# The store of B and C behind gate tile 2 instead of gate tile 4 in the queue of loads

## The chip, the cores and the metric

The kernel runs on all 8 cores of one Trainium2 chip. Each core computes one of the 8 sequences of a batch with the same program and the same weights; no data passes between the cores. The metric is the device time in microseconds of the slowest core.

## What is computed

A decoder layer in three parts, each added to the residual `x` (112 tokens of 1024 channels for each core, fp32). What matters here is the first part, a selective state space layer (cut):

```python
proj = layernorm(x) @ W_in.T                     # 2 * 2048 channels
x, gate = proj[..., :D_IN], proj[..., D_IN:]
x = silu(causal_conv4(x))
ts, B, C = split(x @ W_x.T, 64, 16, 16)          # each normalised to unit mean square
dt = softplus(ts @ W_dt.T + b_dt)
state = state * exp(dt * A) + (dt * x) * B       # scan over 112 steps, 2048 x 16 states
y = sum over n of state * C                      # 16 states to one channel
y = (y + x * D) * silu(gate)
out = y @ W_out.T
```

Then follow an attention to 375 context rows and a router with 64 experts, whose parts are not touched by the change.

## The kernel before

The 2048 channels are 16 tiles of 128. All of the order is written out by hand, engine by engine, and semaphores join the engines.

**Loads.** The weights come through a ring of 11 slots of 512 KB (`wr`, `SLOTS`). `USES` numbers them: n = 0 to 15 are the x tiles of W_in, n = 16 to 31 the gate tiles 0 to 15, n = 32 to 47 the tiles of W_out. SP issues them in this order (`load_tile`, L294); load n waits until tile n - 11 is used (`w_used`). Other transfers are put behind given numbers in the same loop. Behind load n == `BC_AT` stands the group for B and C:

```python
if n == BC_AT:
    sp.wait_ge(bc_ready, 1)
    sp.dma_start(bc_rows, bc[R:SSM, :]).then_inc(bc_stored, 16)
    sp.wait_ge(bc_stored, 16)
    load_states(1, CHUNK, NU).then_inc(c1_in, 16)
    load_states(0, NU, NS).then_inc(b2_in, 16)
    load_states(1, NU, NS).then_inc(c2_in, 16)
```

The 32 rows of B and C (14 KB) are stored to DRAM (L314) and loaded back, broadcast to all 128 partitions (L298): states 4 to 7 of C (224 KB), states 8 to 15 of B (448 KB) and of C (448 KB). The first states (B 0 to 7, C 0 to 3) are broadcast by TensorE instead (`broadcast`, L621). SP can do nothing else while it waits for `bc_ready` or `bc_stored`.

**Scan.** There are 32 units of 8 states (`UNITS`), in which VectorE multiplies B by the input (`drive`, L850; eight of them GpSimd, L376) and scans (`scan`, L861), ScalarE computes the decays exp(dt * A) (L490), GpSimd multiplies the states by C (L389) and TensorE sums them by transposing into PSUM (`sum_states`, L568). The second unit of a pair of tiles needs the later states of B and C.

**Around the change.** TensorE computes gate tiles between these (`gate_tile`, L585; `weights` waits for the load's semaphore `w_in`). A table places halves of gate tiles at quarter steps: `GATE_PE = {0: [4, 5], 0.25: [6, 7], 0.75: [8], 2: [9, 10, 11], ...}`, two halves to a tile, so gate tile 2 stands at step 0, gate tile 3 at 0.25, the first half of gate tile 4 at 0.75. The step sizes (`dt_tiles`, L613) of tiles 2 and 3 stand at 0.25 ahead of gate tile 3; gate tile 4 waits for them to be read (`dt_ready`), since it writes the same PSUM bank. The first sums of states stand at step 1. ScalarE's `gate_exp(0)` (L457) at step 2.25 waits until gate tiles 0 to 3 are used; ScalarE's and VectorE's queues are in order, so the decays behind it wait too.

Of the kernel before, what the change touches and what calls it, by code (L numbers as in the profile page):

```python
# [67 lines left out]
DT_PARTS = [(0, 2), (2, 4), (4, 8), (8, 12), (12, 16)]  # L68


BC_AT = 20


WARM_UP = 12
# [27 lines left out]
def decoder_layer(nc, x, ctx, ctx_t, w_in, w_out, w_x, w_dt, consts, means, w_router, b_router, e_bias, out):  # L102
    bc_rows = nc.dram_tensor("bc_rows", (2 * NS, L), F32, kind="Internal").ap()
    kmean_row = nc.dram_tensor("kmean_row", (SK,), F32, kind="Internal").ap()
    with ExitStack() as stack:
# [182 lines left out]
        def _(sp):  # L288
# [13 lines left out]
            for n in range(len(USES)):  # L302
# [5 lines left out]
                if n == NI - 1:  # L308
                    sp.dma_start(mean_w[:, :], means).then_inc(mean_in, 16)
                    sp.dma_start(wdt[0:R, :], w_dt[0:R, :]).then_inc(wdt_in, 16)  # L310
                    sp.dma_start(wdt[R:R + 1, :], w_dt[R:R + 1, :]).then_inc(wdt_in, 16)
                if n == BC_AT:
                    sp.wait_ge(bc_ready, 1)
# [690 lines left out]
```

## Time and profile before

| | us |
|---|---|
| device time, median of 3 runs | 186.49 |
| lowest and highest of them | 185.94, 188.68 |
| device time of the profiled execution | 185.47 |
| its span, slowest core (core 2) | 183.4 |
| spans of the other cores | 177.6 to 183.1 (core 5: 183.0, core 6: 183.1) |
| busy: PE, DVE, ACT, POOL | 162.6, 129.8, 111.2, 98.0 |
| granted TensorE clock, mean of core 2 | 0.958 |

The span runs from the first to the last instruction of the slowest core; the device time is 2.1 us longer. Busy TensorE time is modelled and overlaps with weight loads, so its 89% don't say that TensorE is at its peak. PE is TensorE, DVE VectorE, ACT ScalarE, POOL GpSimd, SP the engine that issues the loads; L and a number is the line of the kernel. In fp32 a matmul is two instructions in the trace, so the 8 matmuls of a gate tile are x16.

### The profile page before, as it was taken

The page shows a single profiled execution, that of the slowest core. Times are in us where ns is not written, and L with a number is a line of the kernel's source. Part 1 is how long each engine was busy: PE and PEld are TensorE (multiplying, and loading weights), DVE is VectorE, ACT ScalarE, POOL GpSimd, SP SyncE. Part 2 cuts the span into 40 slices and gives each one's busy share as a digit, 9 for nine tenths or more (in the row PEclk, how much of TensorE's full clock was granted, in tenths as well). Part 3 has the DMA queues.
Part 4 walks back from the last instruction along what each step waited for, and adds up shares of the span by engine and source line. Part 5 has one row for each costly group of instructions (what it writes and reads, how often), then busy time and mean ns, then how long its engine had stood idle before and what let it go on. Part 6 is the DMA issues. An engine that isn't in the chain of part 4 may idle for free.

```text
span 183.4 us, 3113 instructions; the slowest of 8 cores (177.6 to 183.4 us)
## 1 busy us (share of the span) xinstructions
PE 162.6 (89%) x1090; PEld 133.9 (73%) x1090; DVE 129.8 (71%) x182; ACT 111.2 (61%) x382; POOL 98.0 (53%) x64
## 2 busy tenths in 40 slices
PE   6799999995993899984999988799998999899982
PEld 6699999994992899983999875654756366356771
DVE  1536455343485997899939999999999994514664
ACT  2245424134496978998759998999897861122140
POOL 1000220202054897749897999888999774950000
PEclk9999999999998589998589999999999999999997
DMA  4899999999039999999999794677000003000003
GB/s 100 276 302 316 323 353 339 241 197 377 27 113 156 330 345 322 295 251 212 202 225 222 236 354 186 216 238 211 37 2 0 0 0 42 4 0 0 0 0 100
DMA packets 9950, 32.79 MB, mean 179 GB/s; under 512 B 1480, under 2 KB 2536, under 8 KB 9743
## 3 DMA queue, kind: packets, MB, share of 16 engines
q1 hardware_dynamic: 9808, 32.49, 61.5%
q8 instruction: 8, 0.13, 0.3%
q10 hardware_dynamic: 128, 0.11, 0.2%
q14 instruction: 6, 0.05, 0.1%
HBM read 32.13 MB, written 0.47 MB: 178 GB/s over the span
## 4 chain that ended last, share of the span: by engine, by line
PE 34%; DMA 19%; DVE 18%; ACT 13%; issue 9%; POOL 5%; SPq 0%; DVEq 0%; ACTq 0%; POOLq 0%
DMA wr<-w_in 11%; DVE h L861 9%; PE shared L585 8%; ACT decay L490 8%; PE decay L585 7%; PE y L568 5%; PE shared L662 4%; DVE drv L850 4%; DMA bc_all<-bc_rows 3%; PE decay L737 3%; POOL h L389 3%; DMA rows<-x 2%; POOL drv L376 2%; PE decay L568 2%; DMA bc_rows<-bc 2%
## 5 line engine op out<-in xcount | busy, mean ns | idle before, releaser
L389 POOL TENSOR_TENSOR h<-h,bc_all 128x896 f32<-128x896 f32 x31 | 64.3, 2093 | 13.4 <-DVE h L861 11.2
L861 DVE TENSOR_TENSOR_SCAN h<-decay,drv 128x896 f32<-128x896 f32 x31 | 62.3, 2014 | 3.8 <-ACT decay L490 3.4
L490 ACT ACTIVATE decay<-decay,a_neg 128x111 f32<-128x111 f32 x220 | 57.2, 345 | 3.3 <-DVE h L861 3.3
L585 PE MATMUL shared<-xnT,wr 128*128 128x112 f32 x256 | 35.7, 299 | 5.6 <-DVE dt L826 3.8
L585 PEld LDWEIGHTS shared<-xnT,wr 128*128 128x128 f32 x256 | 34.1, 215 | 6.2 <-DVE dt L826 4.0
L568 PEld LDWEIGHTS y<-ident,h 128*112 128x112 f32 x240 | 27.5, 137 | 6.8 <-POOL h L389 4.0
L568 PE MATMUL y<-ident,h 128*112 128x128 f32 x240 | 31.2, 278 | 1.4 <-POOL h L389 1.3
L662 PE MATMUL shared<-wr,v 128*112 128x512 f32 x64 | 30.6, 594 | 1.4 <-DVE sg L831 1.4
L585 PE MATMUL decay<-xnT,wr 128*128 128x112 f32 x256 | 29.8, 276 | 0.1
L585 PEld LDWEIGHTS decay<-xnT,wr 128*128 128x128 f32 x256 | 29.1, 192 | 0.4 <-DVE xs L802 0.2
L850 DVE TENSOR_TENSOR drv<-u,bc_all 128x896 f32<-128x896 f32 x24 | 25.7, 1070 | 3.1 <-DMA bc_all<-bc_rows 2.4
L802 DVE SCALAR_TENSOR_TENSOR xs<-decay,cst,xs 128x111 f32<-128x111 f32 (+2 forms) x48 | 15.9, 332 | 16.2 <-ACT xs L429 15.1
L348 POOL TENSOR_TENSOR xd<-xs,cst 128x448 f32<-128x448 f32 x4 | 3.7, 932 | 38.6 <-ACT xs L425 38.6
L429 ACT ACTIVATE xs<-decay,cst 128x112 f32<-128x112 f32 x16 | 7.1, 443 | 20.4 <-PE decay L585 20.4
L376 POOL TENSOR_TENSOR drv<-u_pool,bc_all 128x896 f32<-128x896 f32 x8 | 16.8, 2101 | 0.2 <-POOL u_pool L362 0.2
L662 PEld LDWEIGHTS shared<-wr,v 128*112 128x112 f32 x64 | 10.0, 177 | 8.4 <-issue 6.7
L490 ACT ACTIVATE decay<-dt,a_neg 128x111 f32<-128x111 f32 x36 | 11.6, 364 | 0.0
L362 POOL TENSOR_TENSOR u_pool<-dt,xs 128x448 f32<-128x448 f32 (+1 forms) x5 | 4.8, 952 | 9.5 <-DVE dt L826 9.5
L399 POOL TENSOR_TENSOR kT<-kT,kmean_all 128x375 f32<-128x375 f32 x8 | 8.4, 1084 | 2.5 <-DMA kmean_all<-kmean_row 2.5
L413 ACT COPY xnT<-decay 128x448 f32<-128x448 f32 (+1 forms) x4 | 1.9, 485 | 11.6 <-PE decay L568 11.6
L680 PE MATMUL y<-ident 128*128 128x128 f32 x34 | 6.8, 384 | 1.6 <-POOL ident L341 1.6
L680 PEld LDWEIGHTS y<-ident 128*128 128x128 f32 x34 | 6.4, 290 | 1.6 <-POOL ident L341 1.6
(133 smaller groups left out, 150.6 us busy)
## 6 DMA issues: line engine op xcount, KB each, us to landing
wr<-w_in SPq DMA_DIRECT2D x32, 512.0 KB, 14.3
wr<-w_out SPq DMA_DIRECT2D x16, 512.0 KB, 15.5
kv<-ctx SPq DMA_DIRECT2D x1, 1500.0 KB
kT<-ctx_t SPq DMA_DIRECT2D x1, 1500.0 KB, 37.8
bc_all<-bc_rows SPq DMA_DIRECT2D x2, 448.0 KB, 7.1
wx<-w_x SPq DMA_DIRECT2D x1, 768.0 KB, 17.6
wdt<-w_dt SPq DMA_DIRECT2D x1, 512.0 KB
rows<-x SPq DMA_DIRECT2D x4, 112.0 KB, 4.1
```

The source lines that it names most:

```text
L376: pool.tensor_tensor(drv[:, q % DRIVES, :, :], by_tile(q, u_pool[:, tile // GT % 2, :, :]), by_state(q, 0), ALU.mult).then_inc(pool_drive, 1)
L389: pool.tensor_tensor(hc, hc, by_state(q, 1), ALU.mult).then_inc(hc_done, 1)
L399: pool.tensor_tensor(keys, keys, kmean_all[:, :].rearrange("q (p c) -> q c p", p=SC), ALU.add).then_inc(kT_centred, 1)
L429: act.activation(xs[:, i, :], XB[i % 4][:, 0:L], ACT.Identity, bias=cb[:, i:i + 1], scale=cw[:, i, KC - 1:KC]).then_inc(conv_started, 1)
L490: ins = act.activation(decay[q % DECAYS][:, r, 1:L], src, ACT.Exp, scale=a_neg[:, tile, n0 + r:n0 + r + 1])
L568: return pe.matmul(o, lhsT=i, rhs=ident[0:k, 0:k], start=start, stop=stop, is_transpose=True)
L585: last = pe.matmul(o, lhsT=w[:, k * P:(k + 1) * P], rhs=xnT[:, k, :], start=(k == 0), stop=(k == NK - 1))
L662: last = pe.matmul(OUT[k][0:L, :], lhsT=v[:, t, :], rhs=w[:, k * HALF:(k + 1) * HALF], start=(t == 0), stop=(t == NI - 1))
L680: pe.matmul(o[:, 0:P], lhsT=ident[:, :], rhs=ident[:, :], start=True, stop=True)
L802: dve.scalar_tensor_tensor(xs[:, i, back:L], XB[i % 4][:, 0:L - back], cw[:, i, KC - 1 - back:KC - back], xs[:, i, back:L], ALU.mult, ALU. ...
L850: dve.tensor_tensor(drv[:, q % DRIVES, :, :], by_tile(q, u), by_state(q, 0), ALU.mult).then_inc(drive_done, 1)
L861: dve.tensor_tensor_scan(o, D[q % DECAYS][:, 0:RUNS * L], drv[:, q % DRIVES, :, :].rearrange("p r t -> p (r t)"), 0.0, ALU.mult, ALU.add). ...
```

## The change

The group for B and C stands behind load 18 (gate tile 2) and no longer behind load 20 (gate tile 4):

```diff
-BC_AT = 20
+BC_AT = 18
```

On SP the loads of gate tiles 3 and 4 move behind the store and the three broadcasts. The names are those of the issues' tiles; a row with x5 is five issues in a row:

```order
 L310 DMA wdt<-w_dt 64x2048
 L311 DMA wdt<-w_dt 1x2048
-L294 DMA wr<-w_in 128x1024 [waits w_used] x5
+L294 DMA wr<-w_in 128x1024 [waits w_used] x3
 L314 DMA bc_rows<-bc 32x112 [waits bc_ready]
 L298 DMA bc_all<-bc_rows 128x448 [waits bc_stored]
 L298 DMA bc_all<-bc_rows 128x896 x2
-L294 DMA wr<-w_in 128x1024 [waits w_used] x11
+L294 DMA wr<-w_in 128x1024 [waits w_used] x13
```

Five loads (gate tiles 0 to 4) stood ahead of the store and three do now; eleven (gate tiles 5 to 15) stood behind and thirteen do now. Nothing moves on the other engines. On TensorE the place in question reads, before and after the change alike (w_in7, w_in8 and w_in9 are the semaphores of gate tiles 2, 3 and 4):

```order
69 L585 MATMUL shared1<-xnT,wr 128x112 [waits w_in7]
70 L585 MATMUL shared1<-xnT,wr 128x112 x7
71 L613 MATMUL shared0<-ts,wdt 128x112 [waits c0_copied]
72 L613 MATMUL shared0<-ts,wdt 128x112
73 L585 MATMUL shared1<-xnT,wr 128x112 [waits w_in8]
74 L585 MATMUL shared1<-xnT,wr 128x112 x7
75 L585 MATMUL shared0<-xnT,wr 128x112 [waits w_in9,dt_ready]
76 L585 MATMUL shared0<-xnT,wr 128x112 x3
77 L568 MATMUL y<-ident,xd 112x128 [waits xd_ready]
78 L568 MATMUL y<-ident,xd 112x128
```

The waits for w_in8 and w_in9 are now for loads that SP issues behind the broadcasts; the instructions stay where they were.

## Rows read from the trace of the kernel before

**Rows 1.** The page, part 4: the chain that ended last, shares by engine.
```profile
PE 34%; DMA 19%; DVE 18%; ACT 13%; issue 9%; POOL 5%; SPq 0%; DVEq 0%; ACTq 0%; POOLq 0%
```

**Rows 2.** SP's issues in time (start, us, line, tiles, count), and its wait.
```profile
21.93 6.83 SPq L294 DMA_DIRECT2D wr<-w_in  x5
47.40 0.33 SPq L314 DMA_DIRECT2D bc_rows<-bc  x1
52.07 14.14 SPq L294 DMA_DIRECT2D wr<-w_in  x11
...
SPq L314 <- DVE bc L820: 18.6, 1, 18.6
```

**Rows 3.** Issues to landing (last number, us), windows at 27.5, 51.6 and 52.0.
```profile
wr<-w_in SPq DMA_DIRECT2D x1, 512.0 KB, 20.4
...
bc_all<-bc_rows SPq DMA_DIRECT2D x1, 448.0 KB, 8.5
...
wr<-w_in SPq DMA_DIRECT2D x1, 512.0 KB, 9.8
```

**Rows 4.** Timeline of TensorE, core 2: start, us, instructions, idle time before.
```profile
54.02 0.61 PE L613 MATMUL shared<-ts,wdt 65*128 65x112 f32 x4
...
54.47 1.95 PE L585 MATMUL shared<-xnT,wr 128*128 128x112 f32 x16
...
60.23 2.05 PE L585 MATMUL shared<-xnT,wr 128*128 128x112 f32 x8 [3.81 <-DVE dt L826]
```

**Rows 5.** The chain in order of time, core 2: start, us, what.
```profile
51.11 5.67 DMA bc_all<-bc_rows
...
59.80 0.38 DVE dt L826
...
72.96 0.34 ACT y_t L499
...
74.32 2.03 DVE h L861
```

**Rows 6.** DMA while the store is under way: core 2 (two rows), core 0 (one).
```profile
q8 instruction: 1, 0.02, 2.5%
...
bc_rows<-bc SPq DMA_DIRECT2D x1, 14.0 KB, 3.3
...
bc_rows<-bc SPq DMA_DIRECT2D x1, 14.0 KB, 1.4
```

**Rows 7.** TensorE by window: us, busy, granted clock, DMA, GB/s; last row core 0.
```profile
58.70:65.40 6.70, 5.17 (x24) 0.50 1.01 314
62.00:65.00 3.00, 3.00 (x16) 0.50 0.99 328
86.00:92.70 6.70, 6.00 (x29) 0.50 1.03 206
...
56.50:63.00 6.50, 6.45 (x58) 1.00 0.96 325
```

**Rows 8.** Timeline of ScalarE and VectorE, core 2, behind TensorE's wait.
```profile
60.94 0.56 ACT L457 ACTIVATE gate<-shared 128x448 f32<-128x448 f32 x1
...
63.70 2.02 DVE L861 TENSOR_TENSOR_SCAN h<-decay,drv 128x896 f32<-128x896 f32 x1
...
70.70 0.62 DVE L826 SCALAR_TENSOR_TENSOR dt<-shared,soft 128x448 f32<-128x448 f32 x1 [1.09 <-ACT soft L453]
```

**Rows 9.** Core 5: gate tile 2, `gate_exp(0)`, and the landing of the load at 51.58.
```profile
53.11 3.76 PE L585 MATMUL shared<-xnT,wr 128*128 128x112 f32 x16
...
61.56 0.63 ACT L457 ACTIVATE gate<-shared 128x448 f32<-128x448 f32 x1
...
wr<-w_in SPq DMA_DIRECT2D x1, 512.0 KB, 9.9
```

**Rows 10.** Waits of TensorE in the whole run, core 2: total, times, longest.
```profile
PE shared L585 <- DMA wr<-w_in: 1.8, 1, 1.8
```

## What the change will do: the prediction

> **What bounds the kernel now.** I read the views from the whole to the place. The shares of the chain that ended last come first [rows 1]: no engine holds more than 34%, and 19% of the span is waiting for transfers, so a load that comes late can move the end. Then the issues of SP's queue [rows 2]. SP issues the last five loads of gate weights (gate tiles 0 to 4) in 6.83 us from 21.93, stands until B and C are ready and issues their store at 47.40, and then issues eleven more loads of gate weights from 52.07 on. So SP does nothing for almost 19 us while it waits for `bc_ready`. The times to landing [rows 3] say when each of these arrives: gate tile 4, issued at about 27.5, lands 20.4 us later at 47.9; after the store come the broadcasts of B, which the chain has landed at 56.8 [rows 5], and C (8.5 us from 51.6, landed at 60.1), and the first load behind them, gate tile 5, takes 9.8 us from 52.07 and lands at 61.9.
>
> The reader should now look at what TensorE does in the same stretch [rows 4]: step sizes of tiles 2 and 3 at 54.02, then at 54.47 gate tile 3 (16 instructions, two per matmul in fp32, 1.95 us), then nothing until 60.23. The chain in order of time [rows 5] says that this is the place where the kernel is bound: broadcast of B until 56.8, the second scan, the step sizes on VectorE at 59.80, and from 60.23 to 72.96 TensorE without a gap (gate tile 4, sums, gate tiles, step sizes, sums), then ScalarE's copy of y and the scan at 74.32. What is added to TensorE ahead of 72.96 is added to the end, unless it fits in the hole between 56.4 and 60.2.
>
> **The change, part by part.** Nothing is computed otherwise, and no instruction of the four compute engines moves. Two loads, 512 KB each, go from ahead of the store to behind the three broadcasts.
>
> *What it removes.* The loads of gate tiles 3 and 4 leave the stretch before 47.9. Can the store go earlier? No: SP issues it when `bc_ready` comes at 47.40, and gate tiles 3 and 4 had been issued by 28.8 (21.93 + 6.83). The gain left over is what of gate tile 4 is still moving while the store starts, 47.9 - 47.4 = 0.5 us at most. But the store's round trip is not made of that: on this core it takes 3.3 us, on core 0 only 1.4, and in the 3.3 us there is one packet of the instruction queue, in the 1.4 there is none [rows 6]. That packet is fetched for the program and the change leaves it where it is. I take 0 and keep 0.5 (and, as a rival, 1.9) as bounds of a gain. The projections of the x part don't gain either, since gate tiles 3 and 4 stand behind all their loads in the queue.
>
> *What it adds, on TensorE.* In the queue, gate tile 3 takes the place that gate tile 5 had: it is issued at 52.07 and lands at 52.07 + 9.8 = 61.9, where it had been in the SBUF ahead of gate tile 4, so by 47.9. TensorE comes to it at 54.47 and now stands until 61.9. The step sizes of tiles 2 and 3 were done ahead of it and are not late, so the old wait (until 60.23) is swallowed by the new one, and 61.9 - 60.2 = 1.7 us are added. Then the 1.95 us of gate tile 3, which had lain in the hole, lie behind the wait. Gate tile 4 lands one load later, some 1.6 us (512 KB at the 328 GB/s that the queue moves then [rows 7]), at 63.5; it is needed at 61.9 + 1.95 = 63.85, so it adds nothing. Sum on TensorE: 1.7 + 1.95 = 3.6 us.
>
> *What it adds, on ScalarE.* `gate_exp(0)` waits until gate tile 3 is used. It started at 60.94, long after that had been so; now it can't start before 63.85, +2.9 us, and the decays of the fourth scan are queued behind it, so the scan that began at 63.70 [rows 8] is late by about as much. Until the step sizes at 70.70 VectorE had 1.09 us of idle time [rows 8], so through this path 2.9 - 1.1 = 1.8 us arrive. It runs beside the 3.6 of TensorE and the longer one counts: 3.6. On a core whose VectorE has no such idle time, this path is the one that decides: on core 5 gate tile 5 landed at 51.58 + 9.9 = 61.5, gate tile 3 would be done at 63.4, and its `gate_exp(0)` stood at 61.56 and was on its tight path: +1.9, at a span of 183.0 [rows 9].
>
> *The later loads.* Each stands two loads further back, 2 x 1.6 = 3.2 us, while TensorE comes to each 3.6 us later. No load after gate tile 0 was waited for before: in the whole run one wait of TensorE on a load of gate weights is listed, 1.8 us, and that is gate tile 0 at 42.9 [rows 10]. I take 0.
>
> *The clock.* After the 3.8 us of standing, the granted clock was at its lower level (1.2 of 2.4 GHz) from 58.7 to 65.4 [rows 7], of which 60.2 to 65.4 was work at half pace: the chain shows 2.05 us for the 8 instructions of gate tile 4. Core 5, at the lower level, took 3.76 us for 16 such instructions [rows 9], against 1.95 at the higher. The hole now lasts 7.4 us (54.6 to 61.9). On core 2 the price was paid already, so it may come out the same or better or worse: the low stretch can end sooner behind the new start (gaining 0.9) or later (losing up to 1.8, gate tile 3 alone at half pace). Core 0 had no low stretch behind its shorter hole [rows 7]; cores like it can now get one, and the time is that of the slowest of eight. I take +0.8 and keep -0.9 and +3.6 (gate tile 3, gate tile 4's half and the first sums all at half pace: 1.8 + 0.9 + 0.9) as bounds.
>
> The Trainium skill speaks against this change here (TensorE: Matmul & The Clock Gate, HAM oscillation): a wait for a load in front of a burst of matmuls lets the gate throttle TensorE, so that the burst behind it starts at half pace. Core 2's row after its wait agrees. By that rule every core would pay about as much as core 2 did, not one or two of them.
>
> Sum: 3.6 + 0.8 = 4.4 us. The profiled execution took 185.47 us (span 183.4 and 2.1 around it); the median of the runs shown is 186.49. I start midway, at 186.0: 190.4 us.
>
> **The rivals.**
> *A, the forecast.* TensorE's wait for gate tile 3 takes the place of the wait for the step sizes and the delay goes through to the end on the slow cores: +2.8 to +6 us, 188.8 to 192.0.
> *B, the delay is mostly hidden.* For: several cores had idle time between TensorE and VectorE; core 5 gets only +1.9 through the path through ScalarE at the full clock. Against: on core 2 the chain from 60.23 has no slack, and it is the slowest. It gives 0 to +2.8 us: 186.0 to 188.8.
> *C, the faster one: the store and the broadcasts go through quicker, because the engines are clean when they start.* For: core 0's round trip of 1.4 us against 3.3. The whole group behind it would come 1.9 us sooner (3.3 - 1.4), gate tile 3 as well, and +3.6 would shrink to +1.7, 187.7. To be neutral gate tile 3 has to be in at 60.23 - 1.95 = 58.3, 3.6 us sooner than now; from there on the waits of VectorE (2.38 us) for B would shrink with it, and the time would be 183.6. Against: what made the trips differ is a fetch of instructions, not weights.
> The skill has a rule for it (DMA: Bandwidth & Descriptors, Latency and other measured facts): the fixed cost of a transfer falls where the memory is less loaded. By it the store would be the part to gain, up to the 1.9 us that core 0 shows here. In the trace that stretch is all but empty before the change already: while the 3.3 us run, the one packet of the fetch takes a larger share of the DMA engines than the store's own packets [rows 6].
> *D, more than the forecast.* The low clock is granted for longer, and two loads more in the second half of the program make a later load late (the output weights). For: the same core had a second low stretch later, from 86.0 to 92.7 [rows 7]. Price: 3.6 + 3.6 = 7.2 us or more, 192.0 to 194.
>
> **How the numbers follow.** Chances: A 0.66, B 0.18, C 0.05, D 0.11. The predicted time is A's, 190.4. The range leaves out the lower part of B with C (about 0.1) and the upper part of D (about 0.05): 187.4 to 193.2; A's own is 188.8 to 192.0. Two per cent, about what a measurement of this kernel can tell from no change, are 3.7 us: 189.7. Slower by more: most of A (0.5) and D, 0.61. Within: the rest of A, B, and most of C, 0.37. Faster by more: 0.02.
>
> **What would show it.** In the changed profile: SP issues thirteen loads behind the broadcasts; TensorE waits for a load of gate weights at about 54.5, for 7 us on core 2 (4 to 7 on the others), and its wait for the step sizes at that place is gone; its next work is 16 and not 8 instructions, and the clock is low in it. ScalarE waits for TensorE ahead of `gate_exp(0)`. The broadcasts land at the same distance from `bc_ready` as before. It is wrong if the first load behind the broadcasts lands much sooner than 9.8 us after its issue, if `bc_ready` or the store's round trip comes sooner on all cores, or if VectorE makes up the 3.6 us between 64 and 80.

## The result and the profile after

| | before | changed |
|---|---|---|
| device time, median (lowest to highest) | 186.22 (185.68 to 188.68) | 189.49 (189.13 to 190.22) |
| ratio to before, 95% interval | | 1.019 (1.014 to 1.024) |
| profiled execution: time, span of the slowest core | 185.47, 183.4 (core 2) | 189.13, 187.1 (core 0) |

The change makes the kernel slower by 3.3 us, where 4.4 were forecast. Against the 2% named in the prediction the result is on the edge: the interval reaches over it on one side and not on the other. Two more measurements of the same kernel, beside the experiments below, gave 1.024 (1.017 to 1.031) and 1.024 (1.019 to 1.029). In some executions of any of these kernels the cores of one die run at a lower clock and the time is some per cent longer: the medians include these slow executions, the ratios leave them out, and the profiles of e7, e8 and e9 are of slow ones.

The slowest core is another one now, core 0 for core 2; the store of B and C takes 2.9 us on it (3.3 before on core 2), so the two can be laid side by side. The queue of SP in time:

```profile
21.17 2.39 SPq L294 DMA_DIRECT2D wr<-w_in  x3
46.86 0.33 SPq L314 DMA_DIRECT2D bc_rows<-bc  x1
49.75 1.28 SPq L298 DMA_DIRECT2D bc_all<-bc_rows  x3
51.07 18.77 SPq L294 DMA_DIRECT2D wr<-w_in  x13
```

The landing of the first load behind the broadcasts, issued at 51.07 (issues to landing, the last number in us):

```profile
wr<-w_in SPq DMA_DIRECT2D x1, 512.0 KB, 11.0
```

These answer to [rows 2, 3]: three loads ahead of the store and thirteen behind, and gate tile 3 lands at 51.07 + 11.0 = 62.1. What waited for whom between 46 and 75 us (total, times, longest):

```profile
PE shared L585 <- DMA wr<-w_in: 8.0, 1, 8.0
ACT gate L457 <- PE shared L585: 4.5, 1, 4.5
DVE sg L831 <- ACT gate L467: 4.3, 1, 4.3
DVE drv L850 <- DMA bc_all<-bc_rows: 3.2, 1, 3.2
```

The wait of TensorE for the step sizes, 3.8 us in [rows 4], is not in the list any more; a wait of 8.0 us for a load stands in its place, and behind it ScalarE waits for TensorE and VectorE for ScalarE. VectorE's wait for B is 3.2 us here and was 2.4 on core 2 before, so the broadcasts were not quite where they had been. Timelines of TensorE, ScalarE and VectorE there:

```profile
53.48 0.61 PE L613 MATMUL shared<-ts,wdt 65*128 65x112 f32 x4
62.10 5.42 PE L585 MATMUL shared<-xnT,wr 128*128 128x112 f32 x24 [8.00 <-DMA wr<-w_in]
...
68.44 2.83 PE L585 MATMUL shared<-xnT,wr 128*128 128x112 f32 x24
...
65.89 0.55 ACT L457 ACTIVATE gate<-shared 128x448 f32<-128x448 f32 x1 [4.53 <-PE shared L585]
...
68.64 2.02 DVE L861 TENSOR_TENSOR_SCAN h<-decay,drv 128x896 f32<-128x896 f32 x1 [0.32 <-ACT decay L490]
...
73.75 0.57 ACT L453 ACTIVATE soft<-soft 128x448 f32<-128x448 f32 x1
...
74.47 0.61 DVE L826 SCALAR_TENSOR_TENSOR dt<-shared,soft 128x448 f32<-128x448 f32 x1
```

The first row behind the wait holds gate tile 3 and the first half of gate tile 4, x24 in one: 5.42 us, against 2.83 for the 24 at the full clock at 68.44. The chain gives gate tile 3 alone, and its `x16` took twice the 1.95 us of [rows 4]:

```profile
62.10 3.77 PE shared L585 x16
```

The fourth scan begins at 68.64 where it began at 63.70 [rows 8], 4.9 us later. How much of this reaches the end is read from the scans' starts, core 2 before against core 0 changed:

| scan | 4th | 6th | 7th | 13th | 31st | span |
|---|---|---|---|---|---|---|
| before | 63.70 | 71.24 | 74.32 | 96.33 | 147.88 | 183.4 |
| changed | 68.64 | 75.00 | 77.97 | 98.74 | 150.31 | 187.1 |
| later by | 4.9 | 3.8 | 3.7 | 2.4 | 2.4 | 3.7 |

So 1.2 us are given back between the 7th and the 13th scan, and 1.3 us are lost behind the last. The first goes with the clock: TensorE's low stretch near 90 is about half as long here (91.3 to 94.6) as in [rows 7] (86.0 to 92.7), and the gate tiles in it went faster. TensorE's row there in the kernel before, the same in the changed one, and the changed one's windows (us, busy, granted clock, DMA, GB/s):

```profile
87.13 6.43 PE L585 MATMUL shared<-xnT,wr 128*128 128x112 f32 x32
```

```profile
90.59 5.37 PE L585 MATMUL shared<-xnT,wr 128*128 128x112 f32 x32
```

```profile
57.20:67.30 10.10, 5.20 (x24) 0.50 0.95 302
67.40:91.10 23.70, 20.47 (x182) 1.00 0.98 271
91.30:94.60 3.30, 3.30 (x18) 0.50 1.05 196
```

The second is the store and load of the context's mean, in the chain of the changed kernel (chain in order of time):

```profile
149.45 4.97 DMA kmean_row<-kmean
154.44 5.61 DMA kmean_all<-kmean_row
...
162.32 6.24 POOL kT L399 x6
```

No run ties that round trip to the change: GpSimd's wait for it was between 1.3 and 6.6 us over the eight cores before and between 1.6 and 6.8 after, and core 2 before had a short one (2.5). It is as uneven in the later profiles: 2.4 to 7.8 in e7 and e10, which have the order of loads of the kernel before, and 2.3 to 8.0 in the two further ones of the changed kernel. What makes it long or short was not tried, so 1.3 of the 3.7 us at the end of the table stay without a cause.

### The profile page after: what moved, and what is told of

It reads as the page before. It is cut to its first block, busy times and chain, and to the rows that moved or that the text cites. A ratio compares the mean times of both kernels' runs of the same rounds, so it can differ in the third digit from the quotient of the medians.

```text
span 187.1 us, 3113 instructions; the slowest of 8 cores (178.1 to 187.1 us)
## 1 busy us (share of the span) xinstructions
PE 161.7 (86%) x1090; PEld 131.8 (70%) x1090; DVE 130.0 (69%) x182; ACT 111.4 (60%) x382; POOL 98.0 (52%) x64
## 4 chain that ended last, share of the span: by engine, by line
DMA 26%; DVE 19%; PE 19%; ACT 14%; issue 10%; POOL 9%; SPq 1%; POOLq 1%; DVEq 0%; ACTq 0%
DMA wr<-w_in 17%; DVE h L861 9%; ACT decay L490 8%; PE decay L585 7%; PE shared L585 6%; DVE drv L850 5%; POOL kT L399 4%; DMA kmean_all<-kmean_row 3%; POOL h L389 3%; DMA kmean_row<-kmean 3%; POOL drv L376 2%; DMA rows<-x 2%; DMA bc_rows<-bc 2%; PE y L750 1%; ACT gate L461 1%
## 5 line engine op out<-in xcount | busy, mean ns | idle before, releaser
L568 PE MATMUL y<-ident,h 128*112 128x128 f32 x240 | 30.3, 273 | 1.4 <-POOL h L389 1.3
L568 PEld LDWEIGHTS y<-ident,h 128*112 128x112 f32 x240 | 26.7, 134 | 6.8 <-POOL h L389 4.0
L680 PE MATMUL y<-ident 128*128 128x128 f32 x34 | 6.3, 364 | 1.6 <-POOL ident L341 1.6
L737 PE MATMUL decay<-kT,xnT 128*112 128x375 f32 x16 | 6.4, 505 | 1.0 <-ACT xnT L413 0.6
```

What stands on the lines that cost most here:

```text
L568: return pe.matmul(o, lhsT=i, rhs=ident[0:k, 0:k], start=start, stop=stop, is_transpose=True)
L737: last = pe.matmul(SCORE[0:L, 0:SK], lhsT=xnT[:, k, :], rhs=kT[:, k, :], start=(k == 0), stop=(k == NK - 1))
```

## The experiments

For the comparison of kernels one number is read from every profile beside the time: from the issue of the store of B and C (that is `bc_ready`) to the start of the sixth scan, taken as the mean over the cores whose store took over 2.6 us, since on the others (1.4 to 1.6 us) all that follows is mostly some us sooner. A second one goes from there to the thirteenth scan, mean of all cores. Each is a difference of two rows of a core's timeline. From the 13th to the 31st scan all cores of all kernels take 51.5 to 52.7 us. The kernel before has one profile only; three of the changed kernel differ by 0.6 us in the mean of the sixth scan (27.3 to 27.9), so less than about 1 us in that column says little. The last column of e1 to e3 is not used: on their chip the granted clock was lower in further stretches ahead of the thirteenth scan, as here on core 0 of e3 (us, busy, granted clock, DMA, GB/s):

```profile
78.30:87.50 9.20, 6.68 (x51) 0.81 0.95 232
```

| kernel | ratio to before (95%) | to 6th scan (cores) | to 13th |
|---|---|---|---|
| before | 1 | 22.8 (7) | 24.5 |
| changed, profile above | 1.019 (1.014 to 1.024) | 27.6 (5) | 23.5 |
| changed again, with e6 to e8 | 1.024 (1.017 to 1.031) | 27.3 (6) | 23.6 |
| changed again, with e9 and e10 | 1.024 (1.019 to 1.029) | 27.9 (7) | 23.3 |
| e1: behind gate tile 3 | 1.014 (1.007 to 1.021) | 24.9 (7) | 24.2 |
| e2: gate tiles 3, 4 in the round trip | 1.010 (1.007 to 1.014) | 24.8 (7) | 23.4 |
| e3: 20 matmuls in the wait | 1.017 (1.012 to 1.023) | 26.6 (8) | 23.8 |
| e4: changed, gate_exp(0) later | 1.022 (1.015 to 1.029) | 27.6 (5) | 23.8 |
| e6: behind gate tile 6 | 1.012 (1.004 to 1.019) | 23.8 (8) | 23.6 |
| e7: B's broadcast first | 1.001 (0.997 to 1.006) | 22.0 (6) | 24.3 |
| e8: behind gate tile 1 | not comparable | 31.9 (7) | 22.1 |
| e9: 28 matmuls in the wait | 1.017 (1.008 to 1.026) | 27.1 (8) | 23.0 |
| e10: before, gate_exp(0) later | 1.009 (1.005 to 1.013) | 24.3 (7) | 23.8 |

The theory: where the store takes about 3 us, the first load behind the broadcasts lands some 14 to 15 us behind `bc_ready`; the change puts gate tile 3 there, which TensorE needs up to 8 us sooner (3.7 us sooner on core 4, whose gate tile 2 ran at the low clock); the delay is the rest of the wait, the tile's own time, and the low clock. The rivals: the place of the group in the queue costs by itself; the clock costs nothing; ScalarE's wait and not TensorE's carries the delay.

**The changed kernel again**, beside other experiments on the same chip, without an edit.

> The changed kernel once more, beside the others of this group on one chip. Against before 1.019 (1.014 to 1.024), so 189.5 to 190.5. From bc_ready (issue of the store) to the start of the sixth scan 27 to 28 us on cores whose store takes about 3 us, against 21 to 24.4 before; from there to the thirteenth scan about 23.5.

> The changed kernel beside the two others on one chip: 1.019 to 1.024 of before; sixth scan 27 to 28 us behind the store where that takes about 3 us; gate tile 3 in 3.8 us.

Both came as expected: 190.23 against 187.47, and 191.33 against 187.90 us, the sixth scan at 27.3 and 27.9 in the mean, though 25.8 on core 1 of the first.

**e1, the group behind gate tile 3.**

```diff
-BC_AT = 18
+BC_AT = 19
```

> The store of B and C and their loads stand behind gate tile 3: gate tile 3 is loaded ahead of them again, gate tile 4 alone behind. Theory (the time was lost to the one load that TensorE needs at 54): gate tile 4 now lands where the first load behind the broadcasts lands, 9.8 to 11 us after its issue, at 59 to 62, and is needed at 57 to 60 for its first half; TensorE's added wait is 0 to 2 us and ScalarE's gate_exp(0) does not wait at all. Time 186 to 188, at least 2 us below the changed kernel. Rival (each load put behind the broadcasts costs its share, half of the 3.3 us for one of two): 187.9. Rival (the loss is in the later loads, which all stand further back): 187 to 188 as well, but then TensorE waits for loads after 70.

189.26 against 186.76 us: the ratio is 1.014, above both the theory's range (186 to 188) and the rivals', so gate tile 4 alone costs more than I expected. ScalarE does not wait for `gate_exp(0)`, as expected, but TensorE waited more. Waits of core 3 (slowest) between 46 and 75 us, and TensorE's rows:

```profile
PE shared L585 <- DMA wr<-w_in: 5.8, 1, 5.8
ACT soft L443 <- PE shared L613: 5.0, 2, 3.8
DVE dt L826 <- ACT soft L453: 3.4, 1, 3.4
```

```profile
53.52 1.95 PE L585 MATMUL shared<-xnT,wr 128*128 128x112 f32 x16
61.26 2.02 PE L585 MATMUL shared<-xnT,wr 128*128 128x112 f32 x8 [5.79 <-DMA wr<-w_in]
63.50 1.91 PE L568 MATMUL y<-ident,h 128*112 128x128 f32 x8
```

On this core the step sizes began at 58.4 and the load landed at 61.1, so 2.4 us were lost in TensorE's queue, and the sums (1.91 us, 1.04 at the full clock) ran at half the clock, as they did on core 2 before. VectorE then stood 3.4 us for the step sizes of tiles 4 to 7. The mean of the sixth scan says the same of all cores: +2.1 us for gate tile 4, and +2.7 more for gate tile 3. The prediction's "adds nothing" for gate tile 4 holds only where gate tile 3 waits ahead of it. Behind 68 us TensorE waits for no load on any core of e1, so the rival of the later loads is out.

**e2, both loads in the round trip.** The changed kernel, with loads 19 and 20 taken out of the loop and issued between the store and the wait for it:

```diff
+IN_TRIP = (19, 20)
...
-                load_tile(n)
+                if n not in IN_TRIP:
+                    load_tile(n)
...
                     sp.wait_ge(bc_ready, 1)
                     sp.dma_start(bc_rows, bc[R:SSM, :]).then_inc(bc_stored, 16)
+                    for m in IN_TRIP:
+                        load_tile(m)
                     sp.wait_ge(bc_stored, 16)
```

> As the changed kernel, but the loads of gate tiles 3 and 4 are issued between the store and the wait for it, in the 1.4 to 3.3 us of its round trip. Theory (only the landing of gate tile 3 counts, not on which side of the store it stands): it lands at about 50 to 51, ahead of 54, TensorE's wait for it and ScalarE's wait for gate_exp(0) are gone, and the time is that of before, 186.2, plus up to 1 us since 1 MB lies ahead of the broadcasts (2.5 us at 410 GB/s, of which some 2 to 3 lie in the round trip). Rival (SP's or the queue's order itself costs): 188 to 190.

188.14 against 186.76 us, 1.010: more than the theory had (up to 1 us over before) and by the time alone at the lower end of the rival's 188 to 190, so the profile has to tell them apart. SP's rows on core 1 (the slowest), the landing of gate tile 3, and the waits:

```profile
47.20 0.33 SPq L316 DMA_DIRECT2D bc_rows<-bc  x1
47.57 0.89 SPq L295 DMA_DIRECT2D wr<-w_in  x2
50.52 1.27 SPq L299 DMA_DIRECT2D bc_all<-bc_rows  x3
```

```profile
wr<-w_in SPq DMA_DIRECT2D x1, 512.0 KB, 4.4
```

```profile
PE shared L589 <- DVE dt L830: 6.3, 1, 6.3
DVE drv L854 <- DMA bc_all<-bc_rows: 4.8, 1, 4.8
```

(Lines are some higher here, L830 is L826.) Gate tile 3 lands at 52.0, ahead of its use, and TensorE's wait for a load is gone, though both loads still stand behind the store in the queue. What is left is another cost: 1 MB ahead of the broadcasts makes VectorE wait 4.8 us for B instead of 2.4. So it is the landing that counts for gate tile 3, and of the places behind `bc_ready` that were tried none is free for these two loads.

**e3 and e9, TensorE kept busy in its wait.** Identity matmuls ahead of gate tile 3 into a bank that is free, 20 in e3 and 28 in e9:

```diff
+                    if at == 0.25:
+                        keep_warm(20, YB)
                     for n in GATE_PE.get(at, []):
```

> As the changed kernel, with 20 matmuls of the identity into a free bank on TensorE ahead of gate tile 3, so that it is not idle in its wait (about 4.9 us of the 4 to 8). Nothing is computed otherwise. Theory (in the changed kernel gate tile 3 takes 3.8 us at half the clock where 1.95 would do, and ScalarE waits for it): gate tile 3 runs at the full clock in 1.95 us, gate_exp(0) comes 1.5 to 1.9 us sooner, and the time falls by 1 to 2 us, to 187.5 to 188.5. Rival (the clock costs nothing beyond what the kernel before paid): 189.5, no change.

> As the changed kernel, with 28 matmuls of the identity ahead of gate tile 3 and not 20, about 6.9 us, so that TensorE is not idle for the last 2 to 3 us of its wait. With 20 the clock was low again in gate tile 3 on four cores of eight. Theory (half clock in gate tile 3 costs 1.9 us): gate tile 3 takes 1.95 us on nearly all cores, gate_exp(0) starts 2.0 to 2.2 us behind the landing and not 3.8, the sixth scan starts 25.5 to 26.2 us behind the store where the store takes about 3 us (27.2 to 28.2 in the changed kernel). In time 1 to 2 us less than the changed kernel, if the second stretch at the low clock is not longer for it. Rival (the clock term is small): 27 or more and the same time.

The trace bears the clock term out, and the time doesn't show the 1 to 2 us that both were to bring (189.45 against 186.76, and 191.07 against 187.90). With 20 matmuls, the timeline of core 0, whose wait they filled (two rows), and of core 2, where 2.9 us were left (one):

```profile
61.30 3.23 PE L585 MATMUL shared<-xnT,wr 128*128 128x112 f32 x24
...
63.37 0.55 ACT L457 ACTIVATE gate<-shared 128x448 f32<-128x448 f32 x1 [2.44 <-PE shared L585]
...
63.87 4.39 PE L585 MATMUL shared<-xnT,wr 128*128 128x112 f32 x19 [2.86 <-DMA wr<-w_in]
```

On core 0 `gate_exp(0)` starts 2.1 us behind the restart, and 3.8 in the changed kernel; its sixth scan stands at 26.0. The matmuls have a price as well where they run at the low clock and overrun the landing: with 28 of them gate tile 3 began at 65.6 on core 5, whose load had landed at 62.2, and that was the slowest core:

```profile
58.64 7.14 PE L680 MATMUL y<-ident 128*128 128x128 f32 x56
65.62 2.83 PE L585 MATMUL shared<-xnT,wr 128*128 128x112 f32 x24
```

Where they ended in time (cores 2, 3 and 6 of e9) the sixth scan stood at 25.9 to 26.4, about 1.5 us less than in the changed kernel. Both kernels measured 1.017, which can't be told from 1.019 to 1.024. The clock term is shown on single cores, not in the time.

**e4 and e10, ScalarE's `gate_exp(0)` one unit later**, in the changed kernel and in the one before:

```diff
-GATE_ACT = {2.25: 0, ...
-GATE_DVE = {3: 0, ...
+GATE_ACT = {3.25: 0, ...
+GATE_DVE = {4: 0, ...
```

> As the changed kernel, with gate_exp(0) and its two followers on ScalarE one unit later (step 3.25 and not 2.25), and VectorE's product with them at step 4 and not 3. Theory A (the path through ScalarE decides: it waits 4.5 us for gate tile 3 with the decays of the fourth scan behind it): the fourth scan goes ahead, 3 to 4 us sooner than in the changed kernel; TensorE's step sizes of tiles 4 to 7 now wait for the product, so not all of it arrives; 187.5 to 188.5. Theory B (TensorE's chain of work from gate tile 3 to the copy of y decides, as the prediction had it): the fourth scan is sooner but the scans from the sixth on are where they were, 189.5 or more.

> The kernel before with gate_exp(0) and its followers one unit later, as in e4_late_exp. It gives the own price of that edit. Theory B (in e4 the sixth scan stood 26.3 us behind the store, as in the changed kernel, because TensorE's path alone carries the delay and the edit itself is free): the sixth scan stands at 22 to 23 us here, the time is that of before within 1 us. Theory A (ScalarE's path decides in the changed kernel and the edit only swaps it for a wait of TensorE's step sizes for the product): the edit costs 2 us or more here too, the sixth scan at 24.5 or later, the time 188 or more.

(The 26.3 us for e4 in the second text are the mean of all eight cores, those with the short store included; the changed kernel has 26.1 by that count.)

In e4 the fourth scan began at 62.5 on core 0, 6 us sooner than in the changed kernel, and nothing of it reached the sixth scan: 27.6, and 1.022 in time (190.61 us). But e10 shows that the edit isn't free: 1.5 us at the sixth scan and 1.009 in time (188.78 against 187.90), since TensorE's step sizes of tiles 4 to 7 wait for VectorE's product. So with the edit the change costs 3.3 us at the sixth scan (27.6 - 24.3), and without it 4.8 (27.6 - 22.8). Taking ScalarE's wait out of the way leaves at least 3.3 of 4.8 in place; the remaining 1.5 may be ScalarE's share or the edit's price used up in a wait that was there anyway. That stays open.

**e6, two loads more ahead of the group**, from the other side:

```diff
-BC_AT = 20
+BC_AT = 22
```

> The store of B and C stands behind gate tile 6: two loads more are ahead of it than before. Theory (a load ahead costs only what the DMA engines still move when the store comes, and gate tiles 5 and 6 are issued by 33 and land by 50.5): the store's round trip grows by 0 to 1.5 us and VectorE's wait for B with it, 186.5 to 188. Rival (clean engines matter, the store was the part that the change helps): the trip grows by 2.5 us, two loads of 1.25, 189 or more. Rival (the earlier the group is in the queue the worse, all along): below 186.

188.86 against 187.47 us, 1.012. On core 4, the slowest, the store took 4.0 us and VectorE waited 4.4 us for B:

```profile
bc_rows<-bc SPq DMA_DIRECT2D x1, 14.0 KB, 4.0
```

```profile
DVE drv L850 <- DMA bc_all<-bc_rows: 4.4, 1, 4.4
```

The mean round trip of the eight cores was 3.6 us; before it was 3.2 over the seven that were not short. So two loads more ahead go with a store that takes some 0.4 us longer, within the theory's 0 to 1.5; its 186.5 to 188 us was too low all the same. The group itself also came later in this kernel, at 48.1 on average against 47.2 to 47.3 in the three others measured beside it. I can't explain that, and it weighs about as much in the 1.2% as the 1.0 us at the sixth scan. For the two that the change takes away there was nothing of that kind to win, as the later one lands at 47.9 on core 2 and the store starts at 47.4. The kernel before sits at the best place of the five tried (17, 18, 19, 20, 22).

**e7, B's broadcast ahead of C's first** (in the kernel before):

```diff
-                    load_states(1, CHUNK, NU).then_inc(c1_in, 16)
                     load_states(0, NU, NS).then_inc(b2_in, 16)
+                    load_states(1, CHUNK, NU).then_inc(c1_in, 16)
```

> The kernel before, with B's broadcast (448 KB) issued ahead of the first one of C (224 KB). VectorE waits for B 2.4 us on four cores, GpSimd needs C at the same time but has slack until the first sums at 62. Theory (the chain from bc_ready goes through B's broadcast, the second scan and the step sizes): B lands 1.0 to 1.5 us sooner, and the time falls by 0.5 to 1.3 us, to 185.2 to 186. Rival (something else decides, or C's delay on GpSimd takes its place): no change.

No change: 186.99 against 187.47, 1.001 (0.997 to 1.006). Waits on core 0 between 46 and 75 us:

```profile
POOL h L389 <- DMA bc_all<-bc_rows: 4.3, 1, 4.3
...
DVE drv L850 <- DMA bc_all<-bc_rows: 2.3, 1, 2.3
```

GpSimd's wait doubled (2.1 on core 2 before), as it had to, but VectorE's wait for B is what it was (2.4). Being first in the queue did not make B land sooner on this core; over all cores it came 5.2 us behind the landed store, and 5.4 before.

**e8, gate tile 2 behind the group too.**

```diff
-BC_AT = 18
+BC_AT = 17
```

> The group stands behind gate tile 1: gate tile 2 is behind the broadcasts too. TensorE comes to it at 52.2, ahead of the step sizes of tiles 2 and 3. Theory (TensorE waits in order for the first load behind the broadcasts): it waits until 61 to 62, 9 to 10 us, gate tile 2 takes 3.8 us at half the clock, the step sizes come at 65.5 and are read at 68, 8 us later than before; 193 to 196. Rival (each load moved costs the same, 1.1 to 1.7 us): 191.

The executions scatter widely (192.5 to 203.3 us), so there is no ratio and the profile has to do. Core 6, waits and TensorE's rows:

```profile
ACT soft L443 <- PE shared L613: 10.5, 2, 9.3
DVE dt L826 <- ACT soft L453: 8.2, 1, 8.2
...
PE shared L585 <- DMA wr<-w_in: 7.4, 1, 7.4
```

```profile
61.63 3.75 PE L585 MATMUL shared<-xnT,wr 128*128 128x112 f32 x16 [7.44 <-DMA wr<-w_in]
65.18 1.06 PE L613 MATMUL shared<-ts,wdt 65*128 65x112 f32 x4
```

As the theory had it: the step sizes of tiles 2 and 3 stand behind gate tile 2, come at 65.2, and VectorE waits 8.2 us. The sixth scan is at 31.9, 9.1 us later than before. A load of the same size moved past the same broadcasts cost 2.1, 2.7 and 4.3 us at the sixth scan for gate tiles 4, 3 and 2, and the first two are too close to be told apart. The third is more than either, so what counts is what stands behind the waiting tile on TensorE (here the step sizes of tiles 2 and 3), and not a fixed price for a load.

## Why the prediction was right, and where it was not

*Direction, size and place.* Slower was given 0.61, 190.4 us was forecast, and 189.49 measured (later 190.23 and 191.33, on chips where before took 187.5 and 187.9). The case was A: TensorE waits for the load of gate tile 3, at 54, for 8.0 us on core 0 (7.4 was named for core 2; from 54.6 to 61.9 it is 7.3), and the wait for the step sizes is swallowed by it. On the others, for which 4 to 7 us were named, it was 2.7 to 7.6 us, and core 5, whose gate tile 2 ran at the low clock and whose store was short, did not wait at all.

*What the change removes: nothing.* The store's round trip was 2.9 us on the slowest core and 1.4 on three others, just as one core had 1.4 before; `bc_ready` came at the same time (46.3 us in the mean of the eight cores, before and after). In the profiles with either place the short trip is no more frequent with the group behind load 18 (9 of 48 cores) than behind load 20 (4 of 24). That fits the prediction's argument that an instruction packet and not the weights makes the trip long. Rival C is out, and e6 gives the slope on the other side of the old place.

*Landing and own time, 1.7 + 1.95 us.* The place in the queue behaved nearly as the sum said (11.0 us from issue to landing on core 0, for 9.8), and e8 and e1 confirm that the place and the needed time make the wait.

*The clock, +0.8.* This is the term that was mis-sized, twice. Gate tile 3 ran at half the clock, 3.77 us for 1.95, on six of eight cores and partly on the others, so that term alone was +1.8 at its place, and with it the sixth scan was 4.8 us behind on average and not 3.6 to 4.4. And nothing in the sum was to be given back, while the second low stretch, 6.8 us on seven of eight cores before, lasted 3.4 us on all eight of the changed kernel, which returned 1.0 us by the thirteenth scan (24.5 to 23.5). The two errors nearly cancel: 4.8 - 1.0 = 3.8. That the time came so near the forecast is luck in this part. The rule of the Trainium skill (TensorE: Matmul & The Clock Gate, HAM oscillation) was the better guide for the first: it says that a wait for a load in front of a burst makes the burst start throttled, and six of the eight cores show it in full here.

*ScalarE's path, "+2.9, of which 1.8 arrive".* It was larger: `gate_exp(0)` started at 65.89 and not 60.94, because gate tile 3 took twice as long, and the fourth scan was 4.9 us late. The prediction ranked this path behind TensorE's, and that is the step of it that the trace doesn't bear out: from the fourth scan at 68.64 to the sixth at 75.00 VectorE waits for nothing, and 4.9 less the idle time of 1.1 that is used up is the 3.8 by which the sixth scan is late. TensorE's path came in at almost the same moment: ScalarE had the step sizes ready at 74.32 (73.75 + 0.57), 0.15 us ahead of VectorE. Which of them would bind alone e4 and e10 don't settle.

*The later loads, 0.* It held in the three profiles of the changed kernel: behind 68 us TensorE waits for no load on any core. In e9 alone two cores waited 1.3 and 1.8 us for a tile of W_out.

*Rival B*, the delay hidden by other cores' slack, is not borne out: of the cores with the usual store, the soonest sixth scan in the first profile of the changed kernel (27.2 us) is 2.8 us behind the latest before (24.4), and the soonest in all three (25.8) still 1.4 us.

## What to carry to other kernels

A group that makes the issuing queue wait for a result is a wall for all loads behind it. Ask for each load that is moved behind such a wall when it will land (the wall's time, the group's transfers and its own: 14 to 15 us here) and when the in-order engine comes to it, and what stands behind it on that engine; gate tiles 5 and 6 stand behind it for nothing, since putting them ahead (e6) gained nothing, and the three tiles that were moved behind it cost 2.1, 2.7 and 4.3 us. Taking finished transfers out from in front of a store gains nothing, even though they stand ahead of it in the listing.

## What the runs showed of the hardware

The length of a low stretch of the clock at one place in the program is not fixed: behind the same 2.6 us of idle time it was 6.8 us long on seven of eight cores before and 3.4 us on every core of the changed kernel's first profile, and on 15 of 16 in its two others. From the sixth to the thirteenth scan the one core with 3.4 us before took 23.0 us and the seven others 23.9 to 25.3. It does not go with the order of loads alone: e10, with the order of before and `gate_exp(0)` later, has 3.4 us on six of eight cores. This moved the thirteenth scan by about 1 us and was in no term of the sum; why it comes out so was not tried.

The order of two broadcasts in one queue (448 KB and 224 KB) made almost no difference to when the larger one landed: 5.2 us behind the store when it was first, 5.4 when it was second. And 14 KB stored to DRAM took 1.4 to 1.6 us or 2.7 us and more, one or the other, from core to core and run to run. The two go with what [rows 6] show on two cores: over the thirteen profiles, no packet of an instruction queue moved during the trip on any of the 16 cores with the short one, and on all 88 cores with the long one (2.7 to 4.2 us) one did.
